# Reordered steps in a fused transformer layer: y additions behind the next shift, keys evacuated in halves, down products divided at 2 and 6

### What does this kernel compute?

```python
h = take(W_tok, x) + b_tok                     # [16, 256, 256]
n = layernorm(h)
q, k, v = split(n @ in_proj.T + b_in)          # per head
attn = softmax(q @ k.T * 16 ** -0.5)           # over the 16 positions
h = h + (attn @ v) @ out_proj.T + b_out
n = layernorm(h)
t = lambda w: clip(round(w / mean(abs(w))), -1, 1)
h = h + gelu(n @ t(W1).T + b1) @ t(W2).T + b2  # FF = 1024
```

### Which lines change?

On VectorE, `finish` of a block moves from the end of its down step to the next (up) step, between `softmax_top` (maximum and shift) and `turn_probs`; in up steps `normalise2(s - 1)` moves behind `turn_probs`, `low_part2(s - 1)` behind `low_context`, and `parts(m, 1)` ahead of `residual` (from step 5 on); in down steps `statistics1(s + 4)` moves ahead of `residual`. On ScalarE, the two halves of `keys(s + 1)` are set apart: the first before, the second after `high_context`; in up steps the first half also stands ahead of `values` and the first GELU, the second ahead of `high_part1`, and `high_part2` behind the first GELU. On TensorE, the down products are divided 2, 4, 2 in place of 3, 3, 2. No operation is added or left out.

```diff
--- before.py
+++ after.py
@@ -622,7 +622,8 @@
                     if live(s + 3):
                         normalise1(s + 3)
                 else:
-                    normalise2(s - 1)
+                    finish(down_block(s - 1), 0)
+                    finish(down_block(s - 1), 1)
                 turn_probs(s)
                 if s == 0:
                     low_part1(2)
@@ -634,7 +635,7 @@
                     parts(n, 4)
                     parts(n, 5)
                 else:
-                    low_part2(s - 1)
+                    normalise2(s - 1)
                     if live(s + 3):
                         normalise1(s + 3)
                 scale_context(s)
@@ -663,28 +664,28 @@
                 elif n is not None:
                     parts(n, 7)
                     low_part2(s - 1)
+                    if live(s + 4):
+                        statistics1(s + 4)
                 else:
-                    parts(m, 0)
+                    low_part2(s - 1)
                     if live(s + 4):
                         aggregate1(s + 4)
+                    parts(m, 0)
+                    parts(m, 1)
                 if s >= 3:
                     residual(s)
                     statistics2(s)
                     aggregate2(s)
+                if s == 3:
+                    parts(m, 1)
                 if m is not None:
-                    parts(m, 1)
                     parts(m, 2)
-                elif live(s + 4) and n is not None:
-                    statistics1(s + 4)
                 if live(s + 3):
                     low_part1(s + 3)
                 if live(s + 4) and (s <= 3 or n is not None):
                     aggregate1(s + 4)
                 for j in ternary_at.get(s, ()):
                     ternary(j)
-                if n is not None:
-                    finish(n, 0)
-                    finish(n, 1)
             for f in range(3, FB):
                 parts(LAST - 1, f)
             normalise2(NC - 1)
@@ -832,9 +833,9 @@
                     high_part2(s - 1)
                     if live(s + 1):
                         values(s + 1)
+                        keys(s + 1, 0)
                     high_context(s)
                     if live(s + 1):
-                        keys(s + 1, 0)
                         keys(s + 1, 1)
                     if live(s + 3):
                         high_part1(s + 3)
@@ -842,22 +843,22 @@
                     if live(s + 1):
                         queries(s + 1)
                     exponentials(s)
+                    if live(s + 1):
+                        keys(s + 1, 0)
+                        values(s + 1)
+                    gelu(m, 0)
                     if s > 3:
                         high_part2(s - 1)
-                    if live(s + 1):
-                        values(s + 1)
-                    gelu(m, 0)
                     gelu(m, 1)
                     high_context(s)
                     gelu(m, 2)
                     gelu(m, 3)
                     if s == 3:
                         high_part2(s - 1)
+                    if live(s + 1):
+                        keys(s + 1, 1)
                     if live(s + 3):
                         high_part1(s + 3)
-                    if live(s + 1):
-                        keys(s + 1, 0)
-                        keys(s + 1, 1)
                     for f in range(4, FB):
                         gelu(m, f)
                     if live(s + 1):
@@ -1082,9 +1083,9 @@
                     queries(s + 1)
                     keys(s + 1)
                     values(s + 1)
-                    down_part(n, range(BT), range(0, 3))
+                    down_part(n, range(BT), range(0, 2))
                     contexts(s)
-                    down_part(n, range(BT), range(3, 6))
+                    down_part(n, range(BT), range(2, 6))
                     attn_out(s)
                     down_part(n, range(BT), range(6, FB))
             down_part(LAST - 1, range(BT), range(0, 4))
```

### Where does the old version spend its time?

The page is one execution under the profiler, slowest core; times in us unless marked ns, Lnnn a source line. Parts: engine busy times, 40 slices in busy tenths (PEclk is TensorE's granted clock), DMA queues, the critical chain, the costliest instruction groups (busy, mean ns, idle before and its releaser), DMA issues.

```text
span 329.1 us, 9487 instructions
## 1 busy us (share of the span) xinstructions
PE 274.5 (83%) x3882; PEld 207.7 (63%) x3882; DVE 260.4 (79%) x513; ACT 209.4 (64%) x362; POOL 121.4 (37%) x133
## 2 busy tenths in 40 slices
PE   8694958549496998998899889998999999876996
PEld 8674757548255874677567755775577667633755
DVE  3766666977978899979997999899989887978473
ACT  5253946064459567956796579756985797565080
POOL 2835788336072626362635254212321111111100
PEclk9979797969897999999999999999999999999899
DMA  7597785917667567756785687546454723370501
GB/s 257 92 312 172 133 161 97 163 34 138 98 106 115 89 132 161 126 92 137 153 135 85 133 153 109 94 72 152 77 81 84 159 40 50 95 71 13 98 32 65
DMA packets 55434, 37.55 MB, mean 114 GB/s; under 512 B 35808, under 2 KB 48352, under 8 KB 55136
## 3 DMA queue, kind: packets, MB, share of 16 engines
q1 hardware_dynamic: 45312, 23.49, 31.8%
q0 software_dynamic: 9216, 12.59, 26.3%
q10 hardware_dynamic: 864, 0.88, 0.9%
HBM read 16.23 MB, written 4.19 MB: 62 GB/s over the span
## 4 chain that ended last, share of the span: by engine, by line
DVE 30%; PE 28%; ACT 17%; issue 12%; DMA 8%; POOL 4%; SPq 1%; DVEq 0%; ACTq 0%; POOLq 0%
PE ps L876 28%; ACT k_x L752 6%; ACT act L779 5%; DMA hid<-in_rows 4%; DVE row_max L437 3%; DVE shifted L441 3%; DMA hid<-in_table,idx_sb 3%; POOL hid L297 3%; DVE prob_t L447 3%; ACT prob L731 3%; DVE y L562 2%; DVE ctx_t L464 2%; DVE ctx_n L456 2%; DVE hid L405 2%; DVE stats L411 2%
## 5 line engine op out<-in xcount | busy, mean ns | idle before, releaser
L876 PE MATMUL ps<-n_t,t 128*128 128x512 f16 x256 | 59.8, 383 | 7.2 <-DVE hid L405 4.8
L876 PE MATMUL ps<-t,w 128*128 128x256 bf16 x512 | 61.3, 277 | 3.3 <-DVE w L553 3.3
L752 ACT ACTIVATE k_x<-ps,cols_sb,k_down 128x256 f32<-128x256 f32 x124 | 58.5, 578 | 2.9 <-PE ps L876 2.9
L297 POOL DMA_INDIRECT hid<-in_table,idx_sb x32 | 52.4, 1638 | 19.9 <-DMA hid<-in_rows 11.3
L876 PEld LDWEIGHTS ps<-t,w 128*128 128x128 f16 x512 | 50.1, 99 | 11.5 <-DVE w L553 4.1
L779 ACT ACTIVATE act<-ps,cols_sb 128x512 f32<-128x512 f32 x64 | 41.0, 708 | 12.8 <-PE ps L876 12.7
L876 PEld LDWEIGHTS ps<-n_t,t 128*128 128x128 bf16 x256 | 24.2, 98 | 34.6 <-issue 5.5
L553 DVE TENSOR_TENSOR w<-act,w 128x512 f16<-128x512 f32 x64 | 42.7, 682 | 2.6 <-ACT w L787 1.5
L876 PE MATMUL ps<-v_x,prob_t 128*32 128x68 f32 x1024 | 21.4, 242 | 23.9 <-DVE prob_t L447 23.9
L313 POOL TENSOR_SCALAR var<-mom 128x2 f32<-128x2 f32 x16 | 4.5, 279 | 98.6 <-DVE mom L417 98.6
L876 PE MATMUL ps<-n_t,w_hi 128*128 128x256 f16 x256 | 39.9, 280 | 0.1
(11 more groups left out here) (87 smaller groups left out, 497.3 us busy)
## 6 DMA issues: line engine op xcount, KB each, us to landing
v_x<-v_sb SPq DMA_DIRECT2D x64, 68.0 KB, 3.2
hid<-in_rows SPq DMA_DIRECT2D x16, 256.0 KB, 5.6
hid<-bo_all POOLq DMA_DIRECT2D x16, 256.0 KB, 5.8
hid<-in_rows POOLq DMA_DIRECT2D x16, 256.0 KB, 4.5
out<-y SPq DMA_DIRECT2D x14, 256.0 KB, 2.4
w<-in_w SPq DMA_DIRECT2D x2, 1024.0 KB, 7.1
n_t<-n_parts SPq DMA_TRANSPOSE x60, 3.0
hid<-in_table,idx_sb POOLq DMA_INDIRECT x32, 4.7
```

The lines of the kernel that those rows point to most:

```text
L297: nc.gpsimd.indirect_dma_start(hid[:, tile(c, t)], None, table, bass.IndirectOffsetOnAxis(ap=idx_sb[:, c * T + t:c * T + t + 1], axis=0), ...
L752: last = nc.scalar.activation(k_x[:, c % 2, g, h, :], ps[:, BANK_K, g * CT:(g + 1) * CT], ACT.Identity, bias=cols_sb[:, col:col + 1], scal ...
L876: return nc.tensor.matmul(o, l, r, start=start, stop=stop)
```

### How fast was the old version?

| | us |
|---|---|
| median of 3 runs | 331.1 (331.01 to 331.74) |
| the profiled execution | 330.91 |
| its span | 329.1 |
| TensorE matmul busy | 274.5 (83%) |
| VectorE busy | 260.4 (79%) |
| ScalarE busy | 209.4 (64%) |
| GpSimd busy | 121.4 (37%) |

### Did it help?

Change in run time: -2.6%.

The changed kernel took 322.8 us (median of 4 runs, 321.4 to 324.2) against 331.1 us, a ratio of 0.9738 with a 95% interval of 0.9712 to 0.9764. By that ratio 331.1 us become 322.4, just under the low end of the range that was forecast, 322.5. The ratios and their intervals are of the fast runs alone and are not the quotients of the medians, which are of all runs (here that quotient is 0.975).

The account below looks back on a forecast made before the run. The prediction took each pair of an up and a down step, 33.3 us, as bound by a round trip between engines. Of TensorE's 3.7 us idle it counted 1.0 recovered over 5 pairs: 331.1 - 5 = 326.1 us, range 322.5 to 330.5.

Parts of the forecast that it names:

- the round trip through all three engines: Pair of steps, 33.3 us: set by scores, softmax, contexts, scaling and split, output product, next scores; TensorE works 30.02, VectorE 29.80.
- The additions behind the shift: Up step: 1.25 us of y additions run during ScalarE's exponential; contexts come about 1.0 us earlier, mostly closing TensorE's 1.46 us wait.
- Early keys: ScalarE evacuates half the keys in earlier idle time; TensorE's waits before scores (0.46) and values (0.66) give back up to 1.1 us.
- Fewer products ahead of the contexts: Down step: 24 products ahead of the contexts become 16, about 0.9 us less; VectorE's 1.79 us wait for contexts shrinks.
- The down step's output product: Down step: its output product starts some 1 us earlier, making up for the late softmax.
- 0.6 us late: After the up step: VectorE's added 1.25 us and a context split hardly earlier start the next softmax about 0.6 us late.
- only 1.0 us per pair is recovered: TensorE's idle pieces of 3.7 us in a pair of steps: 1.0 us counted as recovered.
- Five pairs: Up and down steps where the change acts: the gain of 1.0 us counts over 5 pairs, 331.1 to 326.1 us.
- The tail is unchanged: End of the kernel: the short tail keeps its time.
- The other side, at 333.5 us: Up step: moved additions and late GELUs cost 0.5 us per pair, 333.5 us; chance 0.12 of slower by over 0.2%.

### Why the direction was right and the size too small

The time fell by 8.3 us, a ratio of 0.9738 (0.9712 to 0.9764), where 5 us were forecast; by the ratio 331.1 us become 322.4, under the forecast's low end of 322.5. The numbers below are of one up step and the down step behind it, the same two in every kernel, unless said otherwise, and a step is counted from the start of its row maximum, with which its softmax starts.

**The main cause** is that the down steps got shorter, the one followed here by 2.46 us (17.74 to 15.28), because two things that stood one after the other in the path that closes a pair both left it. The first is on ScalarE and TensorE: late keys and queries held TensorE's values, and 24 down products stood between these and the contexts. It acts ahead of the residual, VectorE's first use of the output product. The second is VectorE's order, which acts behind it:

| | row maximum to residual | residual to next row maximum |
|---|---|---|
| kernel before | 13.44 | 4.30 |
| keys and division new, VectorE's order old | 12.31 | 4.30 |
| keys and division old, VectorE's order new | 13.46 | 2.87 |
| whole change | 12.37 | 2.91 |

Each part of the change takes about 1.1 or 1.4 us from its own stretch and leaves the other alone, so the two add up: 1.07 and 1.39 make the 2.46. (In the second row the up step ahead was 4.5 us longer than before, as told below. In all rows but the first ScalarE's high part of the second layernorm, `high_part2`, also stands behind the first GELU; no run put it back alone.) Of VectorE's 1.39 us, the y additions are 0.72: with them alone put back the second stretch is 3.63 us. The other 0.67 (4.30 - 3.63) is `statistics1`, the one VectorE operation that stands in that stretch before and not in the kernel with the additions put back; it now runs ahead of the residual, where VectorE had waited 0.47 us for the output product.

Point by point. Where start times are given below, they are of a pair earlier; this row maximum is of the kernel before,

```profile
171.08 1.22 DVE L437 TENSOR_REDUCE row_max<-ps 128x32 f32<-128x1024 f32 x1
```

and these two are of the changed kernel:

```profile
150.97 1.22 DVE L437 TENSOR_REDUCE row_max<-ps 128x32 f32<-128x1024 f32 x1 [0.42 <-PE ps L877]
...
167.34 1.22 DVE L437 TENSOR_REDUCE row_max<-ps 128x32 f32<-128x1024 f32 x1
```

- *Neither TensorE nor VectorE is full; the pair is bound by the round trip through all three engines.* Right: their work is the same within 1.5 us over the whole kernel, and a pair went from 33.30 to 31.66 us.
- *The additions behind the shift bring the contexts of the up step about 1.0 us earlier.* Right: from the first thing behind the scores (the additions before, the row maximum now) to the contexts went from 6.16 (160.50 - 154.34) to 5.00 us (155.97 - 150.97), and TensorE's wait there from 1.46 to at most 0.15.
- *Early keys remove the waits of 0.46 and 0.66 us.* Right, but not free: half of the keys ahead of the first GELU makes the high part of the up step's context late. With the keys put back the up step took 15.67 in place of 16.38 us. The changed kernel pays 0.71 us for them in the up step, and its pair, at 31.66 us, is longer than that kernel's 31.15: with the new division in place, the early keys cost more than they give.
- *Fewer products ahead of the contexts are worth about 0.9 us.* Wrong for this change. With the old division put back the down step took 15.27 in place of 15.28 us, since the probabilities are not ready earlier anyway (the contexts start 6.13 and 6.12 us behind the row maximum); TensorE's 1.04 us ahead of the contexts only moved behind them. It is worth 0.85 us where the keys are late (16.33 to 15.48): each covers for the other, and with both put back the kernel took 328.1 us, 0.9859 (0.9828 to 0.9890) of before.
- *The down step's output product starts some 1 us earlier.* Right: the forecast has its softmax 0.6 us late, so it needs 1.6 us from the row maximum to the output product, and that time fell from 12.26 (183.34 - 171.08) to 10.72 us (178.06 - 167.34), by 1.54.
- *VectorE carries 1.25 us more in the up step and the split of the context is hardly earlier, so the next softmax, of the down step, starts about 0.6 us late, and only 1.0 us per pair is recovered.* This is the step that failed. From the first thing behind the scores to that row maximum the time went from 16.74 (171.08 - 154.34) to 16.37 us (167.34 - 150.97): 0.37 early and not 0.6 late. The split was hardly earlier (its high part begins 9.24 us behind the mark before, 8.87 now). But the forecast charged VectorE for its added 1.25 us and left out that they take the place of a wait for ScalarE's exponential: with the additions alone put back, VectorE waits there for 1.12 us, and the up step is 16.38 us as in the changed kernel. VectorE's wait of 0.48 us for the output product, ahead of the residual, is gone too. The 0.97 us between 0.37 early and 0.6 late is about what the forecast was short by in the first four pairs: the six gained 2.08, 2.04, 2.06, 1.64, 0.89 and 0.90 us in place of 1.0. Why the last two gained less was not split by a run; it is the pairs of the kernel before that are shorter there (33.71, 33.71, 33.30, then 32.56 and 31.44 us).
- *Five pairs.* There are six from step 3 on; from the first row maximum to the last they became 9.61 us shorter.
- *The tail is unchanged.* Wrong by 2.43 us. In the last up step no projections stand between scores and up products, so the up products wait 3.28 us for the additions to free their banks. With only the last additions put back that wait was 0.36 us and the part from the last row maximum to the end 42.0 in place of 45.0 us. The additions' move thus won in each pair but the last, 3.59 us in all, and lost 3.37 of it once: with all of them put back the kernel took 324.4 us, 0.9724 (0.9665 to 0.9783) of before, not to be told from the changed kernel. Late keys with the new division and the last additions early, the best of each, were not run together.
- *The other side, at 333.5 us: VectorE's up step and late GELUs hold everything.* The up step did get longer by 0.82 us, but 0.71 of it are the keys; the down step won three times the 0.82.

One more is a condition that the forecast didn't see. ScalarE's high part behind the first GELU and VectorE's low part behind the context belong together. With VectorE's old order and the rest of the change the kernel took 345.6 us, 1.0434 (1.0379 to 1.0490) of before: the low part waited 3.58 us ahead of the context's scaling, and the up step took 20.07 us in place of 15.56.

### What carries over to other kernels?

When work moves between two phases that alternate, measure each phase from the same mark (here the row maximum) and charge the moved work only for what exceeds the waits it lands in. Where a wait has two causes in line, undo them singly and together: here the old keys and the old division each cost nothing measurable in the kernel's time alone, and together some 4 us by the ratios (0.9859 against 0.9738). Check the last pass of a loop by itself, since the work that hides a late result may be missing there, and move an operation's producer on one engine only together with its consumer on the other.

### What was not expected of the hardware?

The switch to the GELU table cost one load and no more. The timeline of ScalarE in an up step of the changed kernel:

```profile
156.25 0.60 ACT L762 ACTIVATE v_sb<-ps 128x512 f32<-128x512 f32 x1
156.87 1.28 ACT L780 ACT_TABLE_LOAD   x1
158.17 0.69 ACT L780 ACTIVATE act<-ps,cols_sb 128x512 f32<-128x512 f32 x1
```

From the start of the load to the start of the GELU there are 1.30 us, and 0.02 us lie between the values and the load. The Trainium skill, "ScalarE: Activation LUTs", section "What ACT_TABLE_LOAD costs", gives 1283 ns for the load and about 1380 ns of drain, 2.66 us in all, for every switch to a different set. The load agrees; of a drain of that length these lines show nothing, and the measurement decides.
